# Weights converted by the loading DMA, the diagonal on GpSimd alone, earlier evictions and a seventh input tile in a fused attention layer

## The diff under test

The staging tiles are gone: GpSimd issues DMAs that read f32 and write bf16 into the place where the weights are used, with one semaphore per ring slot. GpSimd still waits for the ring slot before it issues the load. The two diagonal parts are both made on GpSimd, the low one from a remainder of the reciprocal that VectorE makes with two tiny operations. Projections that end in the first half of a step are evicted before that step's exponentials. The input has seven quarter tiles in place of six, the probabilities seven tiles in place of five, GpSimd normalises quarters 1 and 2 in place of 1 and 3, and the ropes of the input stage come after a block's statistics.

```diff
-XS = 6
+XS = 7
 RING = 12
+NPR = 7
...
         if _m % 32 == 31:
             ENDS[_hs // 2].append(_m // 32)
+            MIDDLE[_m // 32] = _hs % 2 == 0
...
+LOADS = [[] for _ in range(NSTEP + LAG + 4)]
+for _e in range(BEFORE, 8 * NSL):
+    LOADS[max(USED.get(_e - RING, 0), 0)].append(_e)
...
+        def load_eighth(e, n):
+
+            if n >= RING:
+                sl, j = divmod(n - RING, 8)
+                if j == 7:
+                    e.wait_ge(S["t_proj"], 4 * sl + 4)
+                else:
+                    e.wait_ge(S["t_wfree"], 7 * sl + j + 1)
+            kind, i = SLICES[n // 8]
+            e.dma_start(out=ring_dst(n), in_=wsrc[kind][128 * i:128 * i + 128, 512 * (n % 8):512 * (n % 8) + 512]
+                        ).then_inc(S["d_s%d" % (n % RING)], 16)
...
+        def load_wo(e, eb, part):
+
+            e.dma_start(out=ww[eb % 3][:, 1024 * part:1024 * part + 1024],
+                        in_=wo[128 * eb:128 * eb + 128, 1024 * part:1024 * part + 1024]
+                        ).then_inc(S["d_o%d%d" % (eb % 3, part)], 16)
...
 # VectorE, in a step of the attention
-                if s >= 2 and (s - 2) % 2 == 1 and s - 2 < NSTEP:
-
-                    k = (s - 2) // 2
-                    e.wait_ge(S["g_hi"], k + 1)
-                    if k >= 2:
-                        e.wait_ge(S["t_pv"], k - 1)
-                    for t in range(2):
-                        rc = st[:, RC + 2 * (k % 4) + t:RC + 2 * (k % 4) + t + 1]
-                        ins = e.scalar_tensor_tensor(dlo[k % 2][:, 128 * t:128 * t + 128], id_b[:], rc,
-                                                     dhi[k % 2][:, 128 * t:128 * t + 128], ALU.mult, ALU.subtract)
-                    ins.then_inc(S["v_lo"], 1)
+
+                    hi = rhi[:, 2 * (k % 4):2 * (k % 4) + 2]
+                    e.wait_ge(S["v_rcp"], k + 1)
+                    e.tensor_copy(hi, rc).then_inc(S["v_rhi"], 1)
+                    e.wait_ge(S["v_rhi"], k + 1)
+                    e.tensor_tensor(st[:, RL + 2 * (k % 4):RL + 2 * (k % 4) + 2], rc, hi, ALU.subtract
+                                    ).then_inc(S["v_rlo"], 1)
...
 # ScalarE, in a step of the attention
+                    for ci in ENDS[s]:
+                        if MIDDLE[ci]:
+                            evac_ring(ci)
                     for b in range(units(s)):
...
                     for ci in ENDS[s]:
-                        evac_ring(ci)
+                        if not MIDDLE[ci]:
+                            evac_ring(ci)
...
 # GpSimd, in a step of the attention
-                    e.wait_ge(S["v_rcp"], k + 1)
+                    e.wait_ge(S["v_rlo"], k + 1)
                     if k >= 2:
                         e.wait_ge(S["t_pv"], k - 1)
                     for t in range(2):
-                        rc = st[:, RC + 2 * (k % 4) + t:RC + 2 * (k % 4) + t + 1]
-                        ins = e.tensor_scalar(dhi[k % 2][:, 128 * t:128 * t + 128], id_b[:], rc, 0.0, ALU.mult, ALU.add)
-                    ins.then_inc(S["g_hi"], 1)
-                for p in CASTS[s]:
-                    cast(p)
+                        c = 2 * (k % 4) + t
+                        e.tensor_scalar(dhi[k % 2][:, 128 * t:128 * t + 128], id_b[:], st[:, RC + c:RC + c + 1], 0.0,
+                                        ALU.mult, ALU.add)
+                        ins = e.tensor_scalar(dlo[k % 2][:, 128 * t:128 * t + 128], id_b[:],
+                                              st[:, RL + c:RL + c + 1], 0.0, ALU.mult, ALU.add)
+                    ins.then_inc(S["g_diag"], 1)
+                for n in LOADS[s]:
+                    load_eighth(e, n)
```

More of the change, by code:

```diff
@@ L74 @@
 ENDS = [[] for _ in range(NSTEP + LAG + 4)]
+MIDDLE = {}
 USED = {}
@@ L79 @@
             ENDS[_hs // 2].append(_m // 32)
+            MIDDLE[_m // 32] = _hs % 2 == 0
         if _m % 128 >= 96 and _m % 4 == 3:
             USED[8 * (_m // 128) + (_m % 32) // 4] = _hs // 2
[L86 to L107, removed]
+IN_EIGHTHS = 12
+BEFORE = 28
+LOADS = [[] for _ in range(NSTEP + LAG + 4)]
+for _e in range(BEFORE, 8 * NSL):
+    LOADS[max(USED.get(_e - RING, 0), 0)].append(_e)
 def unit(s, b):
@@ L205 @@
     NAMES = (
-        "d_con d_x0 d_x1 d_x2 d_x3 d_x4 d_x5 d_w0 d_w1 d_p0 d_p1 d_lows d_vt0 d_vt1 "
-        "d_tr0 d_tr1 d_tr2 d_tr3 d_tr4 d_ctx0 d_ctx1 d_low d_xT0 d_xT1 d_xT2 d_xT3 "
+        "d_con d_x0 d_x1 d_x2 d_x3 d_x4 d_x5 d_x6 d_s0 d_s1 d_s2 d_s3 d_s4 d_s5 d_s6 d_s7 d_s8 d_s9 d_s10 d_s11 "
+        "d_q0a d_q0b d_cs0 d_cs1 d_cs2 d_cs3 d_bc0 d_bc1 d_o00 d_o01 d_o02 d_o03 d_o10 d_o11 d_o12 d_o13 "
+        "d_o20 d_o21 d_o22 d_o23 d_lows d_vt0 d_vt1 "
+        "d_tr0 d_tr1 d_tr2 d_tr3 d_tr4 d_tr5 d_tr6 d_ctx0 d_ctx1 d_low d_xT0 d_xT1 d_xT2 d_xT3 "
         "d_in0 d_in1 d_in2 d_in3 d_in4 d_in5 "
         "d_o0 d_o1 d_o2 d_o3 d_o4 d_o5 d_o6 d_o7 "
-        "v_con v_bn v_agg v_rec v_nmr s_std s_aff g_aff t_tr s_xev g_w t_wfree "
+        "v_con v_bn v_agg v_rec v_nmr s_std s_aff g_aff t_tr s_xev t_wfree "
         "t_R s_lg t_r1 v_rmx s_rex v_rrc v_rsc t_r2 v_sc8 t_ex s_scE v_lows "
-        "t_proj t_q0 s_evac v_rot v_rope t_S v_mask v_mx v_nb s_exp v_sum v_rcp g_hi v_lo t_pv v_rb v_ctx "
+        "t_proj t_q0 s_evac v_rot v_rope t_S v_mask v_mx v_nb s_exp v_sum v_rcp v_rhi v_rlo g_diag t_pv v_rb v_ctx "
         "t_B s_silu t_W v_gate g_add"
@@ L250, in build_nc @@
         wreg = ctx.enter_context(sb("wreg", [128, 10240], BF16))
-        wst = [ctx.enter_context(sb("wst%d" % i, [128, 512], F32)) for i in range(2)]
         k0 = ctx.enter_context(sb("k0", [128, T], BF16))
@@ L259, in build_nc @@
         st = ctx.enter_context(sb("st", [128, 128], F32))
+        rhi = ctx.enter_context(sb("rhi", [128, 8], BF16))
         cosb, sinb, lows = wreg[:, 6144:8192], wreg[:, 8192:10240], wreg[:, 8192:10240]
@@ L281, in build_nc @@
             k1 = c2.enter_context(sb("k1", [128, T], BF16))
-            pr = [c2.enter_context(sb("pr%d" % i, [128, 1024], BF16)) for i in range(5)]
+            pr = [c2.enter_context(sb("pr%d" % i, [128, 1024], BF16)) for i in range(NPR)]
             v1 = c2.enter_context(sb("v1", [128, T], BF16))
@@ L313, in build_nc @@
         C_EPS, C_RMX, C_RSM, C_RRC = 106, 108, 112, 116
-        NM, NB, SM, RS, RC = 0, 12, 24, 40, 48
+        NM, NB, SM, RS, RC, RL = 0, 12, 24, 40, 48, 56
         def ring_dst(e):
@@ new lines, in load_tables @@
+        def load_tables(e, tc):
+            c = slice(512 * tc, 512 * tc + 512)
+            e.dma_start(out=cosb[:, c], in_=cos_t[:, c]).then_inc(S["d_cs%d" % tc], 16)
+            e.dma_start(out=sinb[:, c], in_=sin_t[:, c]).then_inc(S["d_cs%d" % tc], 16)
+        def load_wo(e, eb, part):
+            e.dma_start(out=ww[eb % 3][:, 1024 * part:1024 * part + 1024],
+                        in_=wo[128 * eb:128 * eb + 128, 1024 * part:1024 * part + 1024]
+                        ).then_inc(S["d_o%d%d" % (eb % 3, part)], 16)
@@ L368, in head_q, with normalised @@
             return qr[:, o:o + 128]
+        def normalised(e, g):
+            tb, q = divmod(g, 4)
+            if q in (0, 3):
+                e.wait_ge(S["s_aff"], 2 * tb + (1 if q == 0 else 2))
+            else:
+                e.wait_ge(S["g_aff"], 2 * tb + q)
         def attention_over(e):
@@ L383, in run_sync @@
             e.dma_start(out=mask[:], in_=maskf[:, :]).then_inc(S["d_con"], 16)
-            a = 0
             for tb in range(TBL):
@@ L387, in run_sync @@
                     g = 4 * tb + q
-                    if g == XS - 1:
+                    if g == 5:
                         e.wait_ge(S["v_con"], 4)
                     if g >= XS:
-                        old = g - XS
-                        e.wait_ge(S["s_aff"] if old % 2 == 0 else S["g_aff"], old // 2 + 1)
+                        normalised(e, g - XS)
                     e.dma_start(out=xs[g % XS][:], in_=x_tok[tb * 128:tb * 128 + 128, q * 1024:q * 1024 + 1024]
                                 ).then_inc(S["d_x%d" % (g % XS)], 16)
[L396 to L399, removed]
             for tc in range(4):
@@ L413, in run_sync @@
                             :, 8 * b:8 * b + nb, (r % 2) * 128:(r % 2) * 128 + 128],
-                        in_=pr[u % 5][:, 0:nb * 128]).then_inc(S["d_tr%d" % (u % 5)], 16)
+                        in_=pr[u % NPR][:, 0:nb * 128]).then_inc(S["d_tr%d" % (u % NPR)], 16)
                 for ci in ENDS[s]:
@@ L469, in rope @@
                 e.wait_ge(S["s_evac"], EVI[name] + 1)
-                if n < 4 and EVI[name] < 8:
-                    e.wait_ge(S["g_w"], A_CS + 2 * tc + 2)
+                if EVI[name] < 8:
+                    e.wait_ge(S["d_cs%d" % tc], 32)
                 if ROPED[name] > 1:
@@ L491, in run_vector @@
                 stats(tb, 1)
[L492 to L495, removed]
                 stats(tb, 2)
@@ L504, in run_vector @@
                                        ALU.mult, ALU.mult).then_inc(S["v_nmr"], 1)
+                if i == 3 and tc >= 0:
```

(114 more changed lines are left out.)

## The computation

```python
# per batch row: x is 2048 x 4096, 32 query heads, 8 key/value heads, head size 128
xn = layernorm(x)
q, k, v = xn @ Wq.T, xn @ Wk.T, xn @ Wv.T        # then rope on q and k
attn = softmax(causal(q @ k.T / sqrt(128)))
s = (attn @ v) @ Wo.T
scores = 8 * softmax(xn @ Wr.T + br)             # router over 8 heads of rank 16
low = xn @ A.T
g = silu(2 * sum_over_heads(low * scores @ B.T))
out = x + s * g
```

## The kernel as it stood

| | before |
|---|---|
| median of 3 runs | 3656.45 us |
| profiled execution | 3654.31 us, span 3652.3 us |
| PE busy | 3073.3 us (84%) |
| VectorE busy | 1769.6 us (48%) |
| ScalarE busy | 990.7 us (27%) |
| GpSimd busy | 1159.6 us (32%) |
| casts of weights (line 788) | 349.2 us, 568 of 615 ns |
| diagonal, high part (line 819) | 209.5 us, 512 of 420 ns |
| diagonal, low part (line 585) | 165.5 us, 512 of 364 ns |
| granted clock, mean of the core | 0.926 |

### Its profile

One profiled execution on the slowest core, in us unless ns is written; L12 is line 12 of the kernel. 1 busy time (PEld: TensorE's weight loads), 2 busy tenths in 40 slices (PEclk: granted clock), 3 DMA queues, 4 the chain that ended last, 5 costly groups with the idle time before them and its releaser, 6 DMA issues.

```text
span 3652.3 us, 56027 instructions; the slowest of 8 cores (3614.5 to 3652.3 us)
## 1 busy us (share of the span) xinstructions
PE 3073.3 (84%) x14973; PEld 1515.7 (41%) x15268; DVE 1769.6 (48%) x3925; ACT 990.7 (27%) x2011; POOL 1159.6 (32%) x1976
## 2 busy tenths in 40 slices
PE   3589888888888888888887887887659999999998
PEld 2344444444444444444443444444324444444444
DVE  4523666666666765666665676667630000000000
ACT  4522333333333333333332333334220000000000
POOL 2213222222222222222222222222224544454442
PEclk7799989999999999989899999999869999999999
DMA  7614465564545545456545565556963555555552
GB/s 222 203 61 106 94 117 106 109 116 104 112 109 116 117 105 108 109 111 125 108 99 104 113 119 108 107 108 125 221 168 116 174 148 150 149 148 148 146 149 81
DMA packets 753087, 460.18 MB, mean 126 GB/s; under 512 B 619272, under 2 KB 666768, under 8 KB 752784
## 3 DMA queue, kind: packets, MB, share of 16 engines
q1 hardware_dynamic: 631472, 222.68, 30.9%
q0 software_dynamic: 50880, 166.76, 17.0%
q10 hardware_dynamic: 70432, 67.13, 5.7%
HBM read 258.74 MB, written 50.86 MB: 85 GB/s over the span
## 4 chain that ended last, share of the span: by engine, by line
PE 59%; DMA 13%; issue 11%; DVE 8%; POOL 4%; ACT 3%; ACTq 1%; SPq 1%; DVEq 0%; POOLq 0%
PE pw L1035 23%; PE pb L840 22%; PE pb L977 6%; DMA wst<-wq 5%; PE psS L948 4%; DVE st L554 3%; POOL wreg L788 3%; DMA xs<-x_tok 2%; DMA wst<-wo 2%; DMA wst<-wv 2%; DMA pt<-pr 2%; DMA wst<-wk 1%; PE pb L972 1%; ACT pr L692 1%; DVE st L454 1%
## 5 line engine op out<-in xcount | busy, mean ns | idle before, releaser
L840 PE MATMUL pb<-big,wreg 128*128 128x512 bf16 x5828 | 1480.0, 393 | 12.9 <-issue 3.7
L692 ACT ACTIVATE pr<-psS,st 128x1024 bf16<-128x1024 f32 (+7 forms) x768 | 659.6, 862 | 1610.8 <-DVE st L554 817.4
L840 PEld LDWEIGHTS pb<-big,wreg 128*128 128x128 bf16 x6016 | 595.0, 101 | 680.7 <-issue 83.8
L554 DVE TENSOR_REDUCE st<-psS 128x1 f32<-128x1024 f32 (+7 forms) x768 | 700.1, 912 | 114.3 <-PE psS L948 59.1
L1035 PE MATMUL pw<-big,wreg 128*128 128x512 bf16 x2758 | 620.7, 380 | 4.0 <-ACT gt L743 0.7
L819 POOL TENSOR_SCALAR dhi<-id_b,st 128x128 bf16<-128x128 bf16 x512 | 209.5, 420 | 1096.5 <-DVE st L576 489.1
L788 POOL CAST wreg<-wst 128x512 bf16<-128x512 f32 x568 | 349.2, 615 | 561.5 <-PE pb L840 258.8
L597 DVE TENSOR_TENSOR gt<-gt,pw 128x512 f32<-128x512 f32 x128 | 88.1, 688 | 834.6 <-PE pw L1035 788.3
L948 PE MATMUL psS<-k,qr 128*128 128x512 bf16 (+3 forms) x1270 | 376.4, 363 | 85.0 <-ACT pr L692 81.8
L1035 PEld LDWEIGHTS pw<-big,wreg 128*128 128x128 bf16 x2816 | 275.7, 98 | 334.8 <-issue 4.9
L972 PE MATMUL pb<-dhi,ones 128*128 128x256 bf16 x256 | 74.3, 290 | 346.1 <-DVE dlo L585 171.2
(11 more groups left out here) (74 smaller groups left out, 1824.5 us busy)
## 6 DMA issues: line engine op xcount, KB each, us to landing
wst<-wo POOLq DMA_DIRECT2D x256, 256.0 KB, 4.4
wst<-wq POOLq DMA_DIRECT2D x248, 256.0 KB, 3.5
xs<-x_tok SPq DMA_DIRECT2D x64, 512.0 KB, 5.7
xt<-xT SPq DMA_DIRECT2D x128, 256.0 KB, 3.9
outT<-gt ACTq DMA_DIRECT2D x128, 256.0 KB, 4.1
ctxs<-cst ACTq DMA_DIRECT2D x256, 64.0 KB, 1.6
wst<-wv POOLq DMA_DIRECT2D x60, 256.0 KB, 3.4
wst<-wk POOLq DMA_DIRECT2D x56, 256.0 KB, 3.8
```

The costliest lines, as they stand in the source:

```text
L554: e.reduce_max(st[:, NM + u % 12:NM + u % 12 + 1], psS[:, o:o + n], axis=AX.X, negate=True).then_inc(S["v_mx"], 1)
L692: e.activation(pr[u % 5][:, 0:n], psS[:, u % 3 * 1024:u % 3 * 1024 + n], AF.Exp, bias=bias, scale=1.0, accum_out=st[:, SM + u % 16:SM + u ...
L840: ins = e.matmul(bank[:], ring_w(sl, c), xnt(c, tc), start=(c == 0), stop=(c == NEC - 1))
```

## Timing with the edit

The kernel now needs 7.2% less time.

The changed kernel takes 0.9277 times the time of the one before (95% interval 0.9237 to 0.9317). Its lowest times are 3391.38 and 3392.43 us, against 3655.87 and 3656.45 us before: 264 us less. Some runs had the cores of one die at a lower clock and took longer; all ratios and times here leave these out.

The account below looks back on a forecast made before the run. PE was taken as the bound, full in the last stage but not kept fed in the attention. Gains of 110, 65, 55 and 15 us sum to 245, less about 40: 3656 - 205 = 3450 us, range 3340 to 3570 us.

Parts of the forecast that it names:

- The diagonal: Attention: PE idles 167.4 us behind the diagonal's second half, queued with GpSimd's casts and transfer waits; 110 us taken off.
- The evictions: Attention: of PE's 116.8 us behind evictions, 65 go, as those ahead of the exponentials no longer await the step's maxima.
- The clock: Attention: fewer gaps lift the granted clock from 0.92 to about 0.95 over some 1900 busy us, worth 55 us.
- The input: Input stage, PE waiting behind the normalised quarters: the seventh buffer and a GpSimd without casts give some 15 us.
- The waits that come to light: Waits behind the removed ones, for exponentials and transposed probabilities, would appear and take back about 40 us.
- VectorE "loses its own two": Attention: GpSimd makes four 0.42 us diagonal parts instead of two, and VectorE drops its two; no separate size given.
- The rival: Attention: up to eight unpaced converting loads crowd out probability transposes, stalling PE; about 3700 us; no separate chance given.

## Review

### Why the forecast was right, and what it mis-sized

The main cause of the 264 us is GpSimd's queue. GpSimd works its queue in order, and in the kernel before it made the diagonal that PE needs for each context product behind bursts of weight casts, many with a wait for their transfer and nearly all with a wait of 0.56 us between the cast and the next issue. PE waited 171.2 us for the diagonal in the attention, up to 15.1 us at a time. In the changed kernel these waits are gone, but for one of at most 8.0 us on three of the eight cores. Three measurements show that the queue is the cause. With the converting loads (with the freed tiles and the new input), but with the low part of the diagonal still on VectorE and all evictions behind the exponentials, the kernel took 3458.11 us (ratio 0.9431, against 0.9277 for the full change), 198 us below 3656. With the diagonal on GpSimd alone and the earlier evictions, but the weights still staged and cast by GpSimd, it gained nothing (ratio 0.9989, interval 0.9965 to 1.0012). And with the converting loads and five probability tiles (3399.20 us), but a wait and a cast that nobody reads put in front of each load, the waits for the diagonal came back as 60.2 us and the time rose by 98 us; with a wait between cast and issue as well, they were 137.5 us and the time 3573.48 us (one execution), 174 us above.

The Trainium skill, "PSUM — Partial Sum Buffer", section "Engine vs sequencer instructions", says that the queues of ScalarE, VectorE and GpSimd are strict FIFO; the trace agrees, as the diagonal at 721.21 us starts right behind a row of casts and issues that began over 8 us earlier.

Step by step:

- The forecast (3450 us, a gain of 205 us) had the right way and the right main mechanism, and was 58 us short of the measured gain. That it came this near is in part luck: set against the waits and times measured, its four gains are 104 us too small together, and the 40 us that it set off are 59 us too small.
- The diagonal: it took off 110 of PE's 167 us, since the wait for a free ring slot stays in GpSimd's queue. All of it went on the slowest core. That wait did stay (280.5 us in the changed kernel, ahead of the issues), but it ended early enough for the diagonal.
- The evictions: it took off 65 of 117 us. PE's waits for them fell by 87 us. Put back behind the exponentials, they cost 63 us. This worth isn't a number of its own, though. It was 137 us with the low part of the diagonal on VectorE (3458.11 to 3321.6 us), and with staged casts the waits fell to 23.5 us without a gain, though there the change of the diagonal came in with them.
- The clock: it gave 55 us for a rise from 0.92 to 0.95. The attention's clock rose from 0.91 to 0.95 and PE's busy time fell by some 60 us, for the same products.
- The input: it gave 15 us; 31 us were measured, and 28 to 33 us on the other kernels with the new input (first router product at 193 to 198 us in place of 226 us). Before, the queue that issues the token loads also waited 69.6 us for GpSimd's casts; how much is the seventh tile's was not measured.
- The waits that come to light: 40 us were set off, about 99 us came. The exponentials hold PE for 114.8 us in place of 81.8, transposed probabilities for 57.7 in place of 33.3, and VectorE's copy of the context for 43.3 in place of 1.5 us. Not all of these merely came to light. Most of the first comes with the earlier evictions: ScalarE now waits for the projection to end ahead of the exponentials (440.2 us, up to 5.6 us at a time, none before), and with the evictions put back the exponentials hold PE for 85.1 us. The last belongs to the next point: with the low part on VectorE that wait is 0.6 us, and PE waits 53.2 us for the low part in its place.
- The step that failed: VectorE "loses its own two" counted as a relief. It loses two operations of about 0.36 us, but gets two of about 0.17 us in a place where more hangs on them. The reciprocal, the rounding and the remainder follow one another, each behind the one before, ahead of the rope, the copy that frees the context's bank, and the next maxima. With the diagonal split between the engines again the changed kernel takes 3321.6 us, ratio 0.9076 in place of 0.9277; adding just these two operations to it, with results that nobody reads, brings it back to 3396.32 us, and PE's waits for the low part from 53.2 to 78.7 us and for the exponentials from 92.1 to 109.6 us. So making the diagonal on GpSimd alone cost 70 us beside the earlier evictions, and these two operations are enough for it; what GpSimd's two more operations and VectorE's two fewer did by themselves was not measured, only that together they moved the time by 4 us. With the evictions behind the exponentials the diagonal on GpSimd alone cost nothing (3455.29 against 3458.11 us): PE's waits for the evictions are 177.6 and 147.4 us there.
- The rival, in which unpaced loads crowd out the transposes and the kernel ends at about 3700 us, did not come: the waits for transposed probabilities rose by 24 us, and no run ties even these to the missing pace. With five tiles they were 65.4 us, and with each load held until the one two before it had landed still 65.3 us. The seven probability tiles aren't what kept them small: with five the kernel took 3399.20 us (interval of the ratio 0.9259 to 0.9314 against 0.9237 to 0.9317).

What stays open: the kernel with staged casts, the diagonal on GpSimd alone and the earlier evictions is 85 us longer than the one with the wait, the cast and the second wait in front of its converting loads (spans of 3657.1 and 3571.9 us). 30 us of that are the input (first router product at 228.0 against 198.0 us) and 6 us the last stage. The other 49 us, in the attention, may lie in the f32 writes (GpSimd's DMA queue moved 166.76 MB before and 87.07 MB after) or in the order in which waits, casts and issues stand; no run here tells them apart. Nor was the seventh input tile tried alone.

### What to carry to other kernels

Look at what stands ahead of a small, urgent operation in its engine's queue: a burst of waits and copies on an engine that is mostly idle (GpSimd was busy 32%) can still set PE's pace. Letting a DMA convert while it loads takes such a burst off the engine, all but the issue. And an operation isn't moved for free because it becomes smaller: count the chain of dependent small ones, with their gaps, at the place where they stand, ahead of what the bottleneck waits for, and time each part of a bundled change by itself.

### What was not expected of the hardware

Two operations on 128x2 elements, 172 and 161 ns in the profile of the changed kernel and 0.54 us of VectorE's queue with their gaps in the place read, make an estimated 256 x 0.54 = 138 us of queue, and added to the kernel with the split diagonal they cost 75 us (3321.6 to 3396.32 us), though VectorE was busy for only 1626.64 of the 2177 us of the attention.

The converting loads land later than the plain ones did, from the pages of the two kernels, before and after (line, issuing queue, count, KB, us to landing):

```profile
wst<-wq POOLq DMA_DIRECT2D x248, 256.0 KB, 3.5
```

```profile
wreg<-wq POOLq DMA_DIRECT2D x248, 128.0 KB, 4.4
```

They cost GpSimd about 0.54 us each to issue, as the plain ones did. PE has no wait for these loads in its attention, so the 0.9 us more cost nothing there. Whether the conversion makes them later isn't shown, as more of them can now be under way at once. The Trainium skill, "DMA: Bandwidth & Descriptors", section "SWDGE vs HWDGE vs iDMA", says that a cast during a DMA can only be issued by GpSimd; in the trace all of them are on its queue, so this form of the load keeps the issues on the engine that makes the diagonal.
